# Two-layer graph attention on one Trainium2 chip: the centring of layer 1's W_lin split over ScalarE and VectorE, and a new order at the heads of VectorE's turns 1 and 2

## The chip, the cores and the metric

The kernel runs on the 8 cores of one Trainium2 chip. The 64 graphs of the batch are split 8 to a core, and no core talks to another. Each core has five engines that work side by side and wait for each other by semaphores: TensorE (PE, matrix products), VectorE (DVE), ScalarE (ACT), GpSimd (POOL) and SyncE (SP, which here only issues DMAs). The metric is the device time in microseconds of the slowest core.

## The reference

Every input row is normalised and rectified to h, and two layers of graph attention follow on h. In each layer (H = 384, S = 128 rows to a graph):

```python
m_left = einsum('bsh,oh->bso', h, W_left[l]);  m_right = einsum('bsh,oh->bso', h, W_right[l])
u_left = einsum('bih,bjh->bij', h, m_left) / temper;  u_right = einsum('bih,bjh->bij', h, m_right) / temper
u = u_left * adj_tri + u_left * diag_mask + u_right * swapaxes(adj_tri, 1, 2)
delta_exp_u = exp(u) * adj
attention = delta_exp_u / (sum(delta_exp_u, axis=2, keepdims=True) + 1e-10)
h_lin = einsum('bsh,oh->bso', h, W_lin[l]) + b_lin[l]
ctx = matmul(attention, h_lin)
h = relu(_layer_norm(ctx, ln_a[l], ln_b[l]))
```

The layer norm subtracts the mean over the 384 features. In the last layer the kernel makes that mean zero ahead of time: it subtracts from each row of the turned W_lin[1] (one row holds the weights of one input feature to all 384 outputs) that row's mean, and from b_lin[1] its mean. Then every ctx has the mean zero, and layer 1 needs only a sum of squares. The change concerns this "centring".

## The kernel before, in words

A core holds 8 graphs in two groups of 4. There are four turns: turn 0 is layer 0 of group 0, turn 1 is layer 0 of group 1, turn 2 is layer 1 of group 0, turn 3 (LAST) is layer 1 of group 1. In a turn TensorE computes six "projects" (k = 0 to 5: three blocks of 128 features for the left and three for the right scores, 512 columns each), four "linears" (one for each graph, 384 columns), "scores" (256 columns a product) and "contexts" (the attention times h_lin, 386 or 384 columns). All products are fp32 split in a high and a low half: the high half is a rounded copy (made by ScalarE), the low half is the difference between the full value and the high one (made by VectorE), and three products (high by high, high by low, low by high) are summed. So each result of TensorE goes through ScalarE and then VectorE before the next stage can use its low half, and each weight is split in the same way once.

The order on each engine is written out by hand, and an engine does its list in that order. TensorE's list for turns 1 and 2 is: the six projects, the contexts of the turn before put between them (in turn 1 after projects 1 and 2, in turn 2 inside project 0 and after project 1), then linear 0, scores of graphs 0 and 1, linear 1, scores of graphs 2 and 3, linears 2 and 3. In turn 3 the projects of the first two graphs (256 columns) come first, with the contexts of turn 2 after project 1's high part and after project 3.

Waits that matter here, all TensorE's:

- project k needs the PSUM bank of project k - 3, so it waits until VectorE has made that one's low half (semaphore project_lo);
- the scores need the low halves of projects 3, 4 and 5, one after the other, the last of them with the seventh product;
- a context needs the low half of its h_lin with its second to fifth products (linear_lo); the four contexts of a turn run in two pairs, and a pair is six products;
- linear 0 of turn 2 needs the high half of the centred W_lin[1] with its first product (weight_hi) and the low half with its fourth (weight_lo).

VectorE's list per turn: the statistics of the contexts of the turn before (bn_stats and bn_aggr), the factors from them (GpSimd takes a root between), two of four normalisations (ScalarE does the other two), four block transposes, which release the DMAs that turn the rows round for the next layer (16 moves, 8 on SP's queue and 8 on GpSimd's), and the low halves of the projects between and after these, then the linears and scores.

The centring before the change: VectorE takes the statistics of W_lin[1] (`weight_statistics`, `weight_centre`) in turn 1, GpSimd then subtracts the means in place (`centre_weight`, three instructions of 128x384), ScalarE copies the whole to the high half (`weight`, one instruction of 128x1152) between linears 2 and 3 of turn 1, and GpSimd makes the low half (`weight_low`, one of 128x1152). The bias is centred by VectorE at the head of turn 1 (`bias_centre`, three instructions) and split in halves at the end of turn 1; the halves are used only by one product late in turn 3 (`last_bias`).

## Time and profile before

| what | us |
|---|---|
| median of 3 runs | 121.65 (121.55 to 121.65) |
| the profiled execution, its own time | 121.95 |
| its span on the slowest core (core 6) | 120.2 |
| spans of the 8 cores | 119.4 to 120.2 |
| stretch of the chain that ended last in which only TensorE stands | 67.02 to 113.29 |
| busy: PE, DVE, ACT, POOL | 111.6, 96.5, 61.5, 33.9 |

The profiled execution took 121.95 us, 0.30 us over the median of the unprofiled runs; its span, from the first to the last instruction, leaves 1.75 us of it outside. TensorE is busy in 93% of the span, and its granted clock is full from the start to the last two of forty slices. Its busy time hides short stalls, since the products are pipelined and their ends are modelled: where one group of equal products takes longer than another group with the same count and shape, it stalled in between. Times in the rows are from the start of the span of core 6. Turn 1 runs from about 34 to 61 us, turn 2 to about 86 us, turn 3 from there to the end.

### The profile page before, as it was taken

Reading aid. Unit: us, or ns where it says so; the run is one execution under the profiler, and the core shown is the slowest. Engines: PE = TensorE matmul, PEld = TensorE weight load, DVE = VectorE, ACT = ScalarE, POOL = GpSimd, SP = SyncE. Lnnn points to the kernel's source line nnn. Section 1 sums busy time; section 2 is a strip of 40 time slices with the busy share of each in tenths; the row PEclk is TensorE's granted clock in tenths of the full one; section 3 lists DMA queues with packets and bytes.
Section 4 is the critical chain, followed back from the end, with each engine's and each line's share of the span. In section 5 each row is a group of like instructions: output and inputs, shape, how many; then the busy total and the mean of one; then the engine's idle time right before and its main releaser. Section 6 shows DMA issues by size and latency. Waiting matters only on the chain.

```text
span 120.2 us, 1894 instructions; the slowest of 8 cores (119.4 to 120.2 us)
## 1 busy us (share of the span) xinstructions
PE 111.6 (93%) x651; PEld 100.7 (84%) x651; DVE 96.5 (80%) x227; ACT 61.5 (51%) x130; POOL 33.9 (28%) x53
## 2 busy tenths in 40 slices
PE   6988999999999999999999999999999999999900
PEld 6877988878988888999977788999989999999700
DVE  0667588999776999989698979867699999688791
ACT  4143449495946414425996017319976214643640
POOL 6045000000260623299508030760001300023070
PEclk9999999999999999999999999999999999999985
DMA  3899987999960000064000000360000030300303
GB/s 100 157 248 305 310 146 137 250 155 105 179 220 9 5 0 0 0 140 122 3 0 5 0 0 0 74 172 16 5 3 0 0 131 0 136 0 0 131 3 131
DMA packets 10777, 10.21 MB, mean 85 GB/s; under 512 B 1808, under 2 KB 10512, under 8 KB 10768
## 3 DMA queue, kind: packets, MB, share of 16 engines
q1 hardware_dynamic: 9968, 9.12, 31.6%
q0 software_dynamic: 512, 0.79, 2.7%
q10 hardware_dynamic: 288, 0.20, 0.5%
q8 instruction: 5, 0.08, 0.3%
q14 instruction: 4, 0.03, 0.1%
HBM read 6.95 MB, written 1.57 MB: 71 GB/s over the span
## 4 chain that ended last, share of the span: by engine, by line
PE 57%; DVE 16%; ACT 7%; DMA 7%; SPq 5%; issue 4%; POOL 2%; DVEq 0%; ACTq 0%
PE bank L373 28%; PE bank L440 12%; PE bank L498 9%; DMA x_in<-in_x_dram 5%; PE bank L568 4%; SPq L324 4%; DVE h_lin L956 3%; PE bank L448 2%; PE bank L350 2%; ACT hT_full L691 2%; DMA hT_full<-z_blocks 2%; DVE z_blocks L933 2%; DVE c_bn L1011 2%; DVE nT L945 2%; ACT hT L685 1%
## 5 line engine op out<-in xcount | busy, mean ns | idle before, releaser
L373 PE MATMUL bank<-hT,w 128*128 128x512 f32 (+1 forms) x270 | 53.3, 351 | 0.0
L373 PEld LDWEIGHTS bank<-hT,w 128*128 128x128 f32 x270 | 43.2, 188 | 7.0 <-DVE hT L939 0.6
L697 ACT ACTIVATE nT<-bank 128x512 fp32r<-128x512 f32 (+1 forms) x30 | 15.1, 510 | 17.1 <-PE bank L373 17.0
L440 PE MATMUL bank<-w,hT 128*128 128x384 f32 x117 | 22.1, 337 | 0.0
L440 PEld LDWEIGHTS bank<-w,hT 128*128 128x128 f32 x117 | 20.0, 188 | 0.4 <-ACT hT L649 0.2
L498 PE MATMUL bank<-nT,hT 128*128 128x256 f32 x144 | 18.7, 284 | 0.0
L945 DVE TENSOR_TENSOR nT<-bank,nT 128x512 fp32r<-128x512 f32 (+1 forms) x30 | 16.8, 573 | 1.9 <-ACT nT L697 1.5
L498 PEld LDWEIGHTS bank<-nT,hT 128*128 128x128 f32 x144 | 18.1, 191 | 0.2 <-DVE nT L945 0.2
L1329 POOL TENSOR_TENSOR w<-w_raw,w 128x1152 fp32r<-128x1152 f32 x3 | 8.1, 2700 | 30.3 <-ACT w L641 30.3
L703 ACT ACTIVATE h_lin<-lin_full 128x384 fp32r<-128x384 f32 x15 | 7.6, 520 | 10.6 <-DVE lin_full L951 10.6
L956 DVE TENSOR_TENSOR h_lin<-lin_full,h_lin 128x384 fp32r<-128x384 f32 x15 | 10.4, 699 | 1.6 <-ACT h_lin L703 1.5
L1337 POOL DMA_DIRECT2D hT_full<-z_blocks x16 | 8.9, 566 | 7.9 <-DVE z_blocks L933 7.9
L1342 POOL TENSOR_TENSOR c_root<-c_square,half_pow 128x2 f32<-128x2 f32 (+1 forms) x5 | 3.6, 721 | 26.6 <-ACT hT_full L717 26.6
L568 PE MATMUL bank<-h_lin,expT 128*128 128x386 f32 (+1 forms) x48 | 10.5, 344 | 0.5 <-DVE h_lin L956 0.4
L951 DVE TENSOR_TENSOR lin_full<-bank,bias_row 128x384 f32<-128x384 f32 x15 | 8.2, 551 | 2.7 <-PE bank L440 2.6
L568 PEld LDWEIGHTS bank<-h_lin,expT 128*128 128x128 f32 x48 | 8.3, 188 | 1.8 <-DVE h_lin L956 0.7
L730 ACT ACTIVATE e_full<-u_sum 128x256 f32<-128x256 f32 (+1 forms) x9 | 3.5, 389 | 7.2 <-DVE u_sum L988 7.2
L892 DVE BATCH_NORM_STATS2 x_bn<-x_in 128x6 f32<-128x384 f32 x8 | 4.4, 545 | 3.2 <-DMA x_in<-in_x_dram 3.2
L448 PE MATMUL bank<-w,hT 128*128 128x384 f32 x27 | 5.7, 353 | 0.2 <-ACT hT L649 0.2
L919 DVE SCALAR_TENSOR_TENSOR hT<-bank,hT 128x384 fp32r<-128x384 f32 x8 | 4.3, 553 | 1.9 <-ACT hT L649 1.9
L641 ACT ACTIVATE w<-w_raw 128x1152 fp32r<-128x1152 f32 x5 | 5.7, 1159 | 0.0
L342 PE MATMUL bank<-warm_tile 128*128 128x128 f32 x20 | 4.6, 429 | 1.1 <-DVE warm_tile L1109 1.1
(87 smaller groups left out, 126.2 us busy)
## 6 DMA issues: line engine op xcount, KB each, us to landing
x_in<-in_x_dram SPq DMA_DIRECT2D x8, 192.0 KB, 7.7
w_raw<-in_L_gnn_W_left_dram SPq DMA_DIRECT2D x2, 576.0 KB, 8.2
w_raw<-in_L_gnn_W_right_dram SPq DMA_DIRECT2D x2, 576.0 KB, 11.3
out_dram<-z SPq DMA_DIRECT2D x3, 384.0 KB, 2.7
hT_full<-z_blocks SPq DMA_DIRECT2D x16, 48.0 KB, 2.2
hT_full<-z_blocks POOLq DMA_DIRECT2D x16, 48.0 KB, 2.1
w_raw<-_L_gnn_W_lin_turned_dram SPq DMA_DIRECT2D x3, 192.0 KB, 5.7
w_raw<-_L_gnn_W_lin_turned_dram SPq DMA_DIRECT2D x1, 576.0 KB, 14.8
```

Of the source, the lines that this page charges most:

```text
L373: mm = pe.matmul(project_bank(k, first, end), w[ws][:, layer, m, o, c * 128:(c + 1) * 128], hT[g][hs][:, o, first * S:end * S], start=(ope ...
L440: mm = pe.matmul(linear_bank(t, b)[:, 0:H], hT[g][hs][:, c, b * S:(b + 1) * S], w[ws][:, layer, LIN, c, :], start=(i == 0 and not own_bias ...
L448: return pe.matmul(linear_bank(0, b)[:, 0:H], hT[0][hs][:, c, b * S:(b + 1) * S], w[ws][:, 0, LIN, c, :], start=start, stop=stop)
L498: mm = pe.matmul(score_bank(t, u)[:, (b - first) * 2 * S:(b - first + 1) * 2 * S], hT[group_of(t)][hs][:, c, b * S:(b + 1) * S], nT[ns][:, ...
L568: mm = pe.matmul(context_bank(t, b)[:, 0:wide], expT[es][:, b, :], h_lin[ls][:, b, 0:wide], start=(i == 0), stop=(i == 2))
L697: act.activation(nT[HI][:, c, first:end, m, :], project_bank(k, first, end).rearrange("p (b i) -> p b i", i=S), ACT.Copy).then_inc(project ...
L703: act.activation(h_lin[HI][:, b, 0:H], lin_full[:, b, :], ACT.Copy).then_inc(linear_hi, 1)
L945: dve.tensor_tensor(nT[LO][:, c, first:end, m, :], project_bank(k, first, end).rearrange("p (b i) -> p b i", i=S), nT[HI][:, c, first:end, ...
L951: dve.tensor_tensor(lin_full[:, b, :], linear_bank(t, b)[:, 0:H], bias_row[:, layer_of(t), :], ALU.add).then_inc(linear_full, 1)
L956: dve.tensor_tensor(h_lin[LO][:, b, 0:H], lin_full[:, b, :], h_lin[HI][:, b, 0:H].bitcast(f32), ALU.subtract).then_inc(linear_lo, 1)
L1329: pool.tensor_tensor(w[LO][:, layer, m], w_raw[:, n % RAWS], w[HI][:, layer, m].bitcast(f32), ALU.subtract).then_inc(weight_lo[n], 1)
L1337: pool.dma_start(move_out(side, f), move_in(side, f)).then_inc(z_moved_pool, 16)
```

## The change

1. GpSimd no longer touches W_lin[1]. ScalarE makes the centred high half straight from the raw weights, in three instructions of 128x384 that add the negated row means as a bias (Identity with a per-partition bias), after linear 3 of turn 1 instead of between linears 2 and 3. VectorE makes the low half in three instructions of 128x384 (raw plus negated mean, minus high) in turn 2, after the block transposes and before the low halves of projects 3 to 5. TensorE's linear 0 of turn 2 waits for all three parts of each half.
2. The bias is centred in turn 2 instead of turn 1 (its statistics before the factors of the contexts, the rest after the transposes). Its high half is made by ScalarE after turn 2, its low half by VectorE at the head of turn 3, in front of turn 3's first project low half.
3. At the head of turn 1 VectorE takes the statistics of two of the three blocks of W_lin[1] where the bias was centred, and the low half of project 2 comes after the statistics of contexts 2 and 3 instead of before; the low half of project 3 comes after the transposes instead of before the factors.
4. At the head of turn 2 the low half of project 1 comes after the statistics of contexts 2 and 3, and that of project 2 after the normalisations.

VectorE's list at the head of turn 1 (nT are low halves of projects, c_bn and c_mv the contexts' statistics, w_bn those of W_lin[1]), before:

```order
L945 TENSOR_TENSOR nT<-bank,nT 128x4x128 x2
L1011 BN_STATS c_bn<-bank 128x6 x2
L876 BN_STATS bias_bn<-bias_row 128x6
L878 BN_AGGR bias_mv<-bias_bn 128x2
L880 TENSOR_TENSOR bias_row<-bias_row,bias_mv 128x384
L945 TENSOR_TENSOR nT<-bank,nT 128x4x128
L1011 BN_STATS c_bn<-bank 128x6 x2
L1022 TENSOR_SCALAR c_eps<-bank 128x4
L1031 BN_AGGR c_mv<-c_bn 128x2 x4
L862 BN_STATS w_bn<-w_raw 128x6
```

and in the changed kernel:

```order
L967 TENSOR_TENSOR nT<-bank,nT 128x4x128 x2
L1035 BN_STATS c_bn<-bank 128x6 x2
L876 BN_STATS w_bn<-w_raw 128x6 x2
L1035 BN_STATS c_bn<-bank 128x6 x2
L1046 TENSOR_SCALAR c_eps<-bank 128x4
L1055 BN_AGGR c_mv<-c_bn 128x2 x4
L967 TENSOR_TENSOR nT<-bank,nT 128x4x128
```

The three bias instructions and one nT left the stretch before the contexts' factors, one w_bn moved into it.

VectorE's list in turn 2, from the contexts' moments to the linears, before:

```order
L1022 TENSOR_SCALAR c_eps<-bank 128x4
L1031 BN_AGGR c_mv<-c_bn 128x2 x4
L945 TENSOR_TENSOR nT<-bank,nT 128x4x128
L1046 SCALAR_TENSOR_TENSOR c_den<-c_std,c_eps 128x4
L1049 RECIPROCAL c_inv<-c_den 128x4
L1054 SCALAR_TENSOR_TENSOR c_shift<-c_mv,c_inv 128x4
L1059 TENSOR_SCALAR z<-bank,c_mv,c_inv 128x384 x2
L933 STREAM_TRANSPOSE z_blocks<-z 128x12x32 x4
L945 TENSOR_TENSOR nT<-bank,nT 128x4x128 x3
L951 TENSOR_TENSOR lin_full<-bank,bias_row 128x384
```

and in the changed kernel, from project 1's low half on (bias_bn, bias_mv, bias_row are the bias, w<-w_raw,w_neg,w the low half of W_lin[1]):

```order
L967 TENSOR_TENSOR nT<-bank,nT 128x4x128
L888 BN_STATS bias_bn<-bias_row 128x6
L1070 SCALAR_TENSOR_TENSOR c_den<-c_std,c_eps 128x4
L1073 RECIPROCAL c_inv<-c_den 128x4
L1078 SCALAR_TENSOR_TENSOR c_shift<-c_mv,c_inv 128x4
L1083 TENSOR_SCALAR z<-bank,c_mv,c_inv 128x384 x2
L967 TENSOR_TENSOR nT<-bank,nT 128x4x128
L955 STREAM_TRANSPOSE z_blocks<-z 128x12x32 x4
L894 BN_AGGR bias_mv<-bias_bn 128x2
L896 TENSOR_TENSOR bias_row<-bias_row,bias_mv 128x384
L869 SCALAR_TENSOR_TENSOR w<-w_raw,w_neg,w 128x384 x3
L967 TENSOR_TENSOR nT<-bank,nT 128x4x128 x3
```

Project 2's nT moved from before the factors to behind the normalisations, and five new instructions (two for the bias, three for the weight) stand between the transposes and the last three nT.

VectorE's list where turn 2 ends and turn 3 begins, before:

```order
L939 TENSOR_TENSOR hT<-hT_full,hT 128x4x4x32 x3
L1006 TENSOR_TENSOR expT<-em_full,expT 128x256
L956 TENSOR_TENSOR h_lin<-lin_full,h_lin 128x384 x2
L945 TENSOR_TENSOR nT<-bank,nT 128x2x128 x2
L1022 TENSOR_SCALAR c_eps<-bank 128x2
```

and in the changed kernel:

```order
L1030 TENSOR_TENSOR expT<-em_full,expT 128x256
L980 TENSOR_TENSOR h_lin<-lin_full,h_lin 128x384 x2
L902 TENSOR_TENSOR bias_halves<-bias_row,bias_halves 64x384
L967 TENSOR_TENSOR nT<-bank,nT 128x2x128 x2
L1046 TENSOR_SCALAR c_eps<-bank 128x2
```

The bias's low half (64x384) now stands in front of turn 3's first nT.

The diff:

```diff
--- before.py
+++ after.py
@@ -223,7 +223,6 @@
         centre_stats = sem("centre_stats")
         centre_moments = sem("centre_moments")
         centre_ready = sem("centre_ready")
-        weight_centred = sem("weight_centred")
         bias_stats = sem("bias_stats")
         bias_moments = sem("bias_moments")
         bias_centred = sem("bias_centred")
@@ -249,6 +248,10 @@
         root_set = sem("root_set")
 
         block = ctx.enter_context(nc.Block())
+        def parts(n):
+
+            return CH if WEIGHTS[n] == (CENTRED, LIN) else 1
+
         VECS = 16 * 2
         ROWS = 16 * 3
 
@@ -435,7 +438,7 @@
                     elif t == 0:
                         pe.wait_ge(lin0_lo[2], 1)
                     if b == 0 and n != 0 and (hs, ws) != (LO, HI):
-                        pe.wait_ge((weight_hi, weight_lo)[ws][n], 1)
+                        pe.wait_ge((weight_hi, weight_lo)[ws][n], parts(n))
                     for c in range(CH):
                         mm = pe.matmul(linear_bank(t, b)[:, 0:H], hT[g][hs][:, c, b * S:(b + 1) * S],
                                        w[ws][:, layer, LIN, c, :], start=(i == 0 and not own_bias),
@@ -637,7 +640,11 @@
                 layer, m = WEIGHTS[n]
                 act.wait_ge(raw_loaded[n], 16)
                 if (layer, m) == (CENTRED, LIN):
-                    act.wait_ge(weight_centred, CH)
+                    act.wait_ge(centre_ready, 1)
+                    for c in range(CH):
+                        act.activation(w[HI][:, layer, m, c], w_raw[:, n % RAWS, c], ACT.Identity,
+                                       bias=w_neg[:, c:c + 1]).then_inc(weight_hi[n], 1)
+                    return
                 act.activation(w[HI][:, layer, m], w_raw[:, n % RAWS], ACT.Copy).then_inc(weight_hi[n], 1)
 
             def first_linear_weight(c):
@@ -809,12 +816,11 @@
                     z_moved_full(t - 1, c)
                 exponent_high(t, 1)
                 linear(t, 2)
+                linear(t, 3)
                 if t == 1:
                     weight(len(WEIGHTS) - 1)
-                linear(t, 3)
-                if t == 1:
-                    act.wait_ge(bias_centred, 1)
-                    act.activation(bias_halves[:, :], bias_row[:, LAYERS - 1, :], ACT.Copy).then_inc(bias_hi, 1)
+            act.wait_ge(bias_centred, 1)
+            act.activation(bias_halves[:, :], bias_row[:, LAYERS - 1, :], ACT.Copy).then_inc(bias_hi, 1)
             for k in range(2):
                 context_square(LAST - 1, k)
                 project(LAST, k, 0, 2)
@@ -856,6 +862,14 @@
                 dve.tensor_tensor(w[LO][:, layer, m], w_raw[:, n % RAWS], w[HI][:, layer, m].bitcast(f32),
                                   ALU.subtract).then_inc(weight_lo[n], 1)
 
+            def centred_weight_low(n):
+                layer, m = WEIGHTS[n]
+                for c in range(CH):
+                    dve.wait_ge(weight_hi[n], c + 1)
+                    dve.scalar_tensor_tensor(out=w[LO][:, layer, m, c], in0=w_raw[:, n % RAWS, c],
+                                             scalar=w_neg[:, c:c + 1], in1=w[HI][:, layer, m, c].bitcast(f32),
+                                             op0=ALU.add, op1=ALU.subtract).then_inc(weight_lo[n], 1)
+
             def weight_statistics(n, first, end):
                 dve.wait_ge(raw_loaded[n], 16)
                 for c in range(first, end):
@@ -869,16 +883,24 @@
                 dve.wait_ge(centre_moments, CH)
                 dve.tensor_scalar(w_neg[:, :], w_mv[:, :, 0], -1.0, None, ALU.mult).then_inc(centre_ready, 1)
 
+            def bias_statistics():
+                dve.wait_ge(row_loaded, ROWS)
+                dve.bn_stats(bias_bn[:, :], bias_row[:, CENTRED, :]).then_inc(bias_stats, 1)
+
             def bias_centre():
 
                 own = bias_row[:, CENTRED, :]
-                dve.wait_ge(row_loaded, ROWS)
-                dve.bn_stats(bias_bn[:, :], own).then_inc(bias_stats, 1)
                 dve.wait_ge(bias_stats, 1)
                 dve.bn_aggr(bias_mv[:, :], bias_bn[:, :]).then_inc(bias_moments, 1)
                 dve.wait_ge(bias_moments, 1)
                 dve.tensor_tensor(own, own, bias_mv[:, 0:1].to_broadcast([128, H]),
                                   ALU.subtract).then_inc(bias_centred, 1)
+
+            def bias_low():
+
+                dve.wait_ge(bias_hi, 1)
+                dve.tensor_tensor(bias_halves[64:128, :], bias_row[64:128, LAYERS - 1, :],
+                                  bias_halves[64:128, :].bitcast(f32), ALU.subtract).then_inc(bias_lo, 1)
 
             def first_linear_high(c):
                 dve.wait_ge(lin0_loaded[c], 16)
@@ -947,6 +969,8 @@
                                   nT[HI][:, c, first:end, m, :].bitcast(f32), ALU.subtract).then_inc(project_lo, 1)
 
             def linear_sum(t, b):
+                if (t, b) == (LAST - 1, 0):
+                    dve.wait_ge(bias_centred, 1)
                 dve.wait_ge(linear_mm, GROUP * t + b + 1)
                 dve.tensor_tensor(lin_full[:, b, :], linear_bank(t, b)[:, 0:H], bias_row[:, layer_of(t), :],
                                   ALU.add).then_inc(linear_full, 1)
@@ -1175,34 +1199,37 @@
             choose(1)
 
             for t in range(1, LAST):
-                early = 2 if t == 1 else 1
                 if t == 1:
                     project(t, 0)
                     project(t, 1)
                 context_stats(t - 1, 0)
                 context_stats(t - 1, 1)
                 if t == 1:
-                    bias_centre()
+                    weight_statistics(len(WEIGHTS) - 1, 0, 2)
                 else:
                     project(t, 0)
-                project(t, early)
                 context_stats(t - 1, 2)
                 context_stats(t - 1, 3)
                 context_moments(t - 1, 0, GROUP)
                 if t == 1:
-                    weight_statistics(len(WEIGHTS) - 1, 0, 1)
-                project(t, early + 1)
+                    project(t, 2)
+                else:
+                    project(t, 1)
+                    bias_statistics()
                 context_scale(t - 1, 0, GROUP, t)
                 context_shift(t - 1, 0, GROUP, t)
                 for b in range(2, GROUP):
                     normalise(t - 1, b)
+                if t > 1:
+                    project(t, 2)
                 for b in (2, 3, 0, 1):
                     z_block(t - 1, b)
-                for k in range(early + 2, BLOCKS):
+                if t > 1:
+                    bias_centre()
+                    centred_weight_low(len(WEIGHTS) - 1)
+                for k in range(3, BLOCKS):
                     project(t, k)
                 linear_sum(t, 0)
-                if t == 1:
-                    weight_statistics(len(WEIGHTS) - 1, 1, 2)
                 linear_low(t, 0)
                 score_mask(t, 0)
                 score_add(t, 0)
@@ -1223,12 +1250,9 @@
                 exponent_low(t, 1)
                 linear_low(t, 2)
                 linear_low(t, 3)
-                if t == 1:
-                    dve.wait_ge(bias_hi, 1)
-                    dve.tensor_tensor(bias_halves[64:128, :], bias_row[64:128, LAYERS - 1, :],
-                                      bias_halves[64:128, :].bitcast(f32), ALU.subtract).then_inc(bias_lo, 1)
 
             t = LAST
+            bias_low()
             project(t, 0, 0, 2)
             project(t, 1, 0, 2)
             context_epsilon(t - 1, 0, 2)
@@ -1317,12 +1341,6 @@
                 pool.tensor_tensor(w[LO][:, 0, LIN, c], w_raw[:, 0, c], w[HI][:, 0, LIN, c].bitcast(f32),
                                    ALU.subtract).then_inc(lin0_lo[c], 1)
 
-            def centre_weight(n):
-                pool.wait_ge(centre_ready, 1)
-                for c in range(CH):
-                    pool.tensor_scalar(w_raw[:, n % RAWS, c], w_raw[:, n % RAWS, c], w_neg[:, c:c + 1], None,
-                                       ALU.add).then_inc(weight_centred, 1)
-
             def weight_low(n):
                 layer, m = WEIGHTS[n]
                 pool.wait_ge(weight_hi[n], 1)
@@ -1371,9 +1389,6 @@
             for t in range(LAST - 1):
                 context_std(t, 0, GROUP)
                 z_moves(t)
-                if t == 0:
-                    centre_weight(len(WEIGHTS) - 1)
-                    weight_low(len(WEIGHTS) - 1)
             context_std(LAST - 1, 0, 2)
             context_std(LAST - 1, 2, 4)
             context_std(LAST, 0, 2)
```

## Rows read from the trace of the kernel before

**Rows 1.** Waits of TensorE: engine line, waited for: us in total, times, longest

```profile
PE bank L568 <- DVE h_lin L956: 0.4, 1, 0.4
```

**Rows 2.** Chain that ended last, in order of time: start us, us, what

```profile
67.02 8.38 PE bank L373 x36
```

**Rows 3.** TensorE's timeline, turn 1: start us, us, instruction xcount [idle before]

```profile
42.53 6.46 PE L373 MATMUL bank<-hT,w 128*128 128x512 f32 x27
...
48.82 1.72 PE L440 MATMUL bank<-w,hT 128*128 128x384 f32 x9
...
50.38 2.55 PE L498 MATMUL bank<-nT,hT 128*128 128x256 f32 x18
...
54.33 2.31 PE L498 MATMUL bank<-nT,hT 128*128 128x256 f32 x18
...
65.14 0.87 PE L568 MATMUL bank<-h_lin,expT 128*128 128x386 f32 x4
...
66.40 0.61 PE L568 MATMUL bank<-h_lin,expT 128*128 128x384 f32 x2 [0.40 <-DVE h_lin L956]
```

**Rows 4.** TensorE's timeline, turns 2 and 3

```profile
75.24 1.73 PE L440 MATMUL bank<-w,hT 128*128 128x384 f32 x9
...
88.41 3.01 PE L373 MATMUL bank<-hT,w 128*128 128x256 f32 x24
...
91.26 1.22 PE L568 MATMUL bank<-h_lin,expT 128*128 128x386 f32 x6
```

**Rows 5.** VectorE's timeline, turn 1 and its end

```profile
41.71 1.59 DVE L880 TENSOR_TENSOR bias_row<-bias_row,bias_mv 128x384 f32<-128x384 f32 x1
...
48.07 1.94 DVE L933 STREAM_TRANSPOSE z_blocks<-z 128x384 f32<-128x384 f32 x4
...
49.94 1.25 DVE L945 TENSOR_TENSOR nT<-bank,nT 128x512 fp32r<-128x512 f32 x2
...
63.60 2.74 DVE L956 TENSOR_TENSOR h_lin<-lin_full,h_lin 128x384 fp32r<-128x384 f32 x1 [0.63 <-ACT h_lin L703]
...
66.38 0.56 DVE L1228 TENSOR_TENSOR bias_halves<-bias_row,bias_halves 64x384 fp32r<-64x384 f32 x1
```

**Rows 6.** GpSimd's timeline, turn 1

```profile
63.24 2.69 POOL L1329 TENSOR_TENSOR w<-w_raw,w 128x1152 fp32r<-128x1152 f32 x1 [4.55 <-ACT w L641]
```

**Rows 7.** GpSimd's timeline, turn 2

```profile
75.74 4.41 POOL L1337 DMA_DIRECT2D hT_full<-z_blocks  x8 [3.94 <-DVE z_blocks L933]
```

**Rows 8.** ScalarE's timeline, turn 1

```profile
47.01 1.23 ACT L740 ACTIVATE z<-bank,c_shift,c_inv 128x384 f32<-128x384 f32 x2 [1.59 <-DVE c_shift L1054]
...
62.01 1.15 ACT L641 ACTIVATE w<-w_raw 128x1152 fp32r<-128x1152 f32 x1
```

**Rows 9.** VectorE's timeline, turn 2

```profile
69.23 1.02 DVE L1011 BATCH_NORM_STATS2 c_bn<-bank 128x6 f32<-128x384 f32 x2
...
71.83 0.16 DVE L1046 SCALAR_TENSOR_TENSOR c_den<-c_std,c_eps 128x4 f32<-128x4 f32 x1 [0.59 <-POOL c_std L1346]
...
72.32 1.26 DVE L1059 TENSOR_SCALAR z<-bank,c_mv,c_inv 128x384 f32<-128x384 f32 x2
...
73.49 1.95 DVE L933 STREAM_TRANSPOSE z_blocks<-z 128x384 f32<-128x384 f32 x4
...
75.37 1.85 DVE L945 TENSOR_TENSOR nT<-bank,nT 128x512 fp32r<-128x512 f32 x3
...
78.27 0.56 DVE L956 TENSOR_TENSOR h_lin<-lin_full,h_lin 128x384 fp32r<-128x384 f32 x1 [0.59 <-ACT h_lin L703]
```

**Rows 10.** VectorE's timeline, the turn from 2 to 3

```profile
88.61 1.02 DVE L956 TENSOR_TENSOR h_lin<-lin_full,h_lin 128x384 fp32r<-128x384 f32 x2
...
89.55 0.42 DVE L945 TENSOR_TENSOR nT<-bank,nT 128x256 fp32r<-128x256 f32 x1
...
90.23 0.42 DVE L945 TENSOR_TENSOR nT<-bank,nT 128x256 fp32r<-128x256 f32 x1 [0.27 <-ACT nT L697]
...
92.29 0.62 DVE L1087 SCALAR_TENSOR_TENSOR z<-z,c_inv,b_row 128x384 f32<-128x384 f32 x1
```

## The prediction

> **What bounds the kernel now.** I read the page first, then TensorE's waits, the chain of waits, and the timelines of TensorE, VectorE, GpSimd and ScalarE over turns 1 to 3. The page has TensorE busy for 111.6 of 120.2 us. The chain that ended last is TensorE's own work from 67.02 on [rows 2], with no other engine in it up to 113.29 (table above). So a time saved or lost on VectorE counts only where TensorE's next product is late by it, and after 67 us every such delay, or its removal, goes one for one into the end.
>
> TensorE's waits name one place of interest, 0.4 us for h_lin [rows 1]. The timeline shows more, when equal groups are compared. Two places in turn 1 stall:
>
> Place A, the first scores of turn 1: 18 products took 2.55 us, the next 18 of the same shape 2.31 [rows 3], so 0.24 was lost. The seventh product, which needs project 5's low half, was due at 50.38 + 6 x 0.12 = 51.10 (about 0.17 of a group's duration is the end of its last product and lies beside the next group, so products of this shape start (2.31 - 0.17) / 18 = 0.12 apart; contexts by the same reckoning 0.177, linears 0.174); the low halves of projects 4 and 5 were done at 49.94 + 1.25 = 51.19 [rows 5]. 0.09 late, 0.24 lost.
>
> Place B, the last contexts of layer 0: six products run from 65.14 to 66.40 + 0.61 = 67.01, so 1.87 us, where the same six in turn 3 take 1.22 [rows 3, 4]: 0.65 lost. They wait for the low half of the last h_lin, which took 2.74 us (63.60 to 66.34) [rows 5] while GpSimd's 2.69 us subtraction of W_lin[1] ran from 63.24 [rows 6]; the same instruction takes 0.56 when GpSimd reads nothing [rows 9]. The product was due at 65.14 + 4 x 0.177 = 65.85 and its data came 0.49 late, for 0.65 lost. At both places the price is the lateness plus 0.15. I use that rule for new stalls.
>
> **The change part by part.** The sum is made against the profiled execution (121.95 us).
>
> GpSimd's work on W_lin[1]. Three centrings and the 2.69 us low half go [rows 6]. The low half's going ends place B: VectorE does the last h_lin in about 0.56, by 63.2, 2.6 us before it is due. Gain 0.65. The centrings (around 55 us) go too, which speeds a few VectorE instructions there, with TensorE not waiting for them: nothing.
>
> ScalarE's high half. One copy of 1.15 [rows 8] becomes three of a third of the width. Bounds from below and above: a third of the copy with ScalarE's overlap is about 0.42, a normalisation of the same width with per-partition operands costs 1.23 for two [rows 8], so 0.6 each. It comes to 1.3 to 1.8 us instead of 1.15. It now stands behind both last h_lin instead of between them. It ends at some 63.4, before project 0 of turn 2 is wanted there; the high half is needed at 74. Cost nothing, covered by some 10 us.
> The Trainium skill ("ScalarE: Activation LUTs", What ACT_TABLE_LOAD costs) states about 280 + 0.833 N ns for an ACTIVATE with a pointer bias, with an overlap of 93 ns between neighbours; an estimate by it is 1.6 us for the three, within the bounds, with no change of the sum.
>
> Head of turn 1. Leave: the bias's statistics (a pair of such takes 1.02, rows 9), its aggregate, and a subtraction of 1.59, itself stretched by GpSimd's low half of W_right[1] [rows 5]; about 2.2 us with their overlaps. The low half of project 3 (0.6) goes behind the transposes. Enters: one more bn_stats (0.47) before the statistics of contexts 2 and 3. VectorE then waits for contexts 2 and 3 (TensorE's next group starts at 42.53, rows 3, and their results are there 0.2 later) and for GpSimd's root, and the transposes start at 46.5 instead of 48.07 [rows 5]. They end at 48.4; the low halves of projects 3 and 4 follow to 49.6, and project 5's, whose product is followed by linear 0 at 48.82 [rows 3] and whose high half ScalarE has at 49.6, is done at 50.3. It is due at 51.10, so place A's 0.24 goes, with 0.8 to spare. The moves of the transposed rows start 1.5 us earlier too, which takes a wait off ScalarE, but no product waits for it: nothing.
>
> Sum so far: -0.24 - 0.65 = -0.89. From place B on TensorE is 0.89 earlier, and I place turn 2 against that.
>
> Turn 2's head. The last contexts of layer 0 end at 64.90 + 1.22 = 66.12, and VectorE, no longer late, takes the last statistics at about 66.15 instead of 69.70 (the second of the pair of 69.23) [rows 9]. From that instruction to the first normalisation it was 72.32 - 69.70 = 2.62 us, 0.59 of it idle for GpSimd's root [rows 9], which holds the added bias statistics (0.54). So the normalisations start at 68.77. Then 1.17 (to the transposes, rows 9), the low half of project 2 at 0.62 (1.85 for three), the transposes at 75.37 - 73.49 = 1.88 [rows 9]: 72.44. Now the new work: the bias's aggregate and subtraction 0.21 + 0.47 (unstretched, GpSimd only issues moves then), and three low halves of W_lin[1]. The trace has no such instruction; the nearest is a scalar-tensor-tensor of 128x384 with a per-partition scalar, 0.62, and 0.53 from its start to the next one's [rows 10]; the plain subtraction of that size, 0.56 with 0.47, is the lower bound, and 0.67 by a normalisation's pace the upper. At 0.53 they end at 73.12 + 3 x 0.53 + 0.09 = 74.80 (74.6 to 75.3 by the bounds). TensorE's linear 0 starts at 75.24 - 0.89 = 74.35 [rows 4] and needs them with its fourth product, at 74.35 + 0.52 = 74.87. On time by 0.07. The last three project low halves then end at 74.71 + 1.85 = 76.56 and the seventh product of the scores is due at 74.35 + 1.56 + 0.72 = 76.63: on time by 0.07 again. Two places on the edge. If VectorE is 0.1 later than I have it, each place has a price of 0.15 and a bit, though a stall at the first gives VectorE the room for the second. I put 0.10 (0 to 0.55; with the cover gone altogether the whole chain's lateness).
>
> Turn 3's head. VectorE goes straight from turn 2's last h_lin low half to project 0's low half of turn 3: that ran from 89.55 to 89.97 [rows 10]. TensorE's project 3 of turn 3 needs it, at 91.26 - 9 x 0.119 = 90.19 [rows 4]. 0.22 to spare. In between now stands the bias's low half: 0.56 long [rows 5], 0.47 to 0.56 from start to start. Project 0's low half ends at 90.44 to 90.53, 0.25 to 0.34 late, which costs 0.40 to 0.49; a bound from below is the lateness without the 0.15, 0.25. ScalarE's high half of the bias (0.5) lies in an idle stretch before its squares. VectorE's work up to there hangs on TensorE's last linear of turn 2, so being earlier in turn 1 buys nothing here. Project 1's low half had waited 0.27 for ScalarE [rows 10], which swallows most of the delay behind. I take +0.42.
>
> The end of turn 1 loses the bias's low half (0.56, rows 5), off TensorE's path.
>
> Sum: -0.89 + 0.10 + 0.42 = -0.37. The own time would be 121.58. The profiled execution lies 0.30 above the median of the runs, so in their terms 121.65 - 0.37 = 121.3.
>
> **The rivals.** What a measurement of this kernel can tell from no change is about 0.2%, 0.24 us: faster means under 121.41, slower over 121.89.
>
> Rival 1, turn 2's edge is missed. The two gains and turn 3's stall as above, but the new work in turn 2 is 0.2 to 0.4 us slower than taken, and linear 0 and the scores stall for 0.3 to 0.55 together. Net -0.17 to +0.08: 121.6. For it: both places have 0.07 in hand, out of a chain of a dozen durations. Against: the chain is built of rows of this very stretch.
>
> Rival 2, turn 3's stall is not there (the bias's low half slips into a gap, or the bank's release is later needed than I count). Net -0.8 to -0.9: 120.8. For it: only 0.3 of lateness decides. Against: VectorE is busy from 88.61 to 89.97 without a gap [rows 10].
>
> Rival 3, slower: the new low halves of W_lin[1] on VectorE meet GpSimd's issuing of the eight moves, which follow the transposes at once and last 4.41 us [rows 7], and each new instruction is held for one issue of 0.55, as the h_lin was held by GpSimd's subtraction. The three then end 1.6 us later, at 76.4; linear 0 stalls 1.7: net +1.2, 122.9. It decides once the hold is over 0.6 us in all. For it: the new instructions read two tensors from SBUF, as the held one did. Against: an h_lin low half at 78.27 ran in 0.56 with the moves being issued [rows 7, 9].
> The Trainium skill ("SBUF — State Buffer", Who interferes with whom) states that a VectorE instruction with two SBUF inputs contends only with a GpSimd instruction that reads SBUF, and one in a two-port mode with any; by it this rival is nil, as none of the new ones is a copy or a plain tensor-scalar. The 2.74 us h_lin beside a GpSimd subtraction is the side of the rule that the trace shows.
>
> **How the numbers follow.** The forecast (about 121.3, own range 121.0 to 121.5) has 0.60, rival 1 0.22, rival 2 0.10, rival 3 0.04, something unseen 0.04, half of it slower. Faster: most of the forecast's 0.60 (0.53), rival 2 and the rest 0.01: 0.64. Slower: rival 3, half of the unseen and the tail of rival 1: 0.08. Same: 0.28. The range runs from within rival 2's reach to all of rival 1's likely part: 120.95 to 121.75.
>
> **What would show it.** In the profile of the changed kernel: the last h_lin low half of turn 1 at some 0.56 and no wait of TensorE for it; the first scores of turn 1 at 2.31; place B's six contexts at 1.22. For the losses: in turn 3 the group of 24 products after the contexts, 3.01 before, at 3.4 us; in turn 2 the linear 0 group at 1.73 and the scores at 2.31 where there is no stall, more by the stall's size where there is. GpSimd shows no work on W_lin[1]. I am wrong if turn 3's group stays at 3.0, if turn 2's groups have grown by more than 0.3 together, or if the three new low halves take over 0.7 each.

## The result and the profile after

The changed kernel takes 122.09 us (median of 6 runs, 121.93 to 122.25) against 121.65 before: the ratio is 1.0033, with a 95% interval of 1.0021 to 1.0045. It is slower, by about 0.4 us, where 121.3 was forecast. In a few executions of the kernels below the cores of one die ran at a lower clock (0.82) and the time was some 11 us longer; they are left out of every median here.

| what | before | after |
|---|---|---|
| median, us | 121.65 | 122.09 |
| the profiled execution, own time | 121.95 | 122.25 |
| its span on the slowest core | 120.2 | 120.0 |
| own time less the longest span, profiled execution | 1.75 | 2.25 |
| the same, median of all executions with spans listed | 1.73 (28 of them, taken later) | 2.20 (6) |

The last two lines hold the answer: the span became shorter, as forecast, and the part outside the span became 0.47 us longer, which I had taken as fixed.

First the span. TensorE's timeline of the changed kernel, turn 1 (start us, us, instruction, count; [idle before]):

```profile
50.03 2.31 PE L501 MATMUL bank<-nT,hT 128*128 128x256 f32 x18
...
53.75 2.31 PE L501 MATMUL bank<-nT,hT 128*128 128x256 f32 x18
...
64.55 1.23 PE L571 MATMUL bank<-h_lin,expT 128*128 128x386 f32 x6
```

Both stalls of turn 1 are gone: the first scores take 2.31 us, where they took 2.55, and the six contexts of place B 1.23, where they stretched over 1.87 [rows 3]. From a group's start to the next group's start, place A gave 0.24 us and place B 0.65. The next two groups of turn 2 and the crossing into turn 3:

```profile
74.01 1.77 PE L443 MATMUL bank<-w,hT 128*128 128x384 f32 x9
75.61 2.35 PE L501 MATMUL bank<-nT,hT 128*128 128x256 f32 x18
...
87.26 1.98 PE L376 MATMUL bank<-hT,w 128*128 128x256 f32 x15
89.58 1.30 PE L376 MATMUL bank<-hT,w 128*128 128x256 f32 x9 [0.34 <-DVE nT L967]
```

Linear 0 and the scores of turn 2 are 0.04 longer each than 1.73 and 2.31: the two places on the edge cost 0.08 together. The 24 products of turn 3 that took 3.01 [rows 4] are now two groups with a wait for VectorE between, and last from 87.26 to 90.88, 3.62 us: a new stall of 0.61.

VectorE's timeline of the changed kernel over the same places:

```profile
72.10 0.13 DVE L894 BATCH_NORM_AGGREGATE bias_mv<-bias_bn 128x2 f32<-128x6 f32 x1
72.27 0.56 DVE L896 TENSOR_TENSOR bias_row<-bias_row,bias_mv 128x384 f32<-128x384 f32 x1
72.74 1.67 DVE L869 SCALAR_TENSOR_TENSOR w<-w_raw,w_neg,w 128x384 fp32r<-128x384 f32 x3
74.33 1.88 DVE L967 TENSOR_TENSOR nT<-bank,nT 128x512 fp32r<-128x512 f32 x3
...
87.46 1.02 DVE L980 TENSOR_TENSOR h_lin<-lin_full,h_lin 128x384 fp32r<-128x384 f32 x2
88.51 0.56 DVE L902 TENSOR_TENSOR bias_halves<-bias_row,bias_halves 64x384 fp32r<-64x384 f32 x1
89.10 0.76 DVE L967 TENSOR_TENSOR nT<-bank,nT 128x256 fp32r<-128x256 f32 x2
```

The three new low halves of W_lin[1] take 1.67 us, which is 0.53 from start to start, with GpSimd's moves being issued beside them (from 72.47):

```profile
66.88 1.05 POOL L1364 TENSOR_TENSOR c_std<-c_mv,half_pow 128x4 f32<-128x4 f32 x1 [13.92 <-DVE c_mv L1055]
72.47 4.37 POOL L1355 DMA_DIRECT2D hT_full<-z_blocks  x8 [4.55 <-DVE z_blocks L955]
```

So rival 3 is out: 1.67 us for three is what the same form takes alone [rows 10]. The Trainium skill ("SBUF — State Buffer", Who interferes with whom) has a VectorE instruction with two SBUF inputs contend only with a GpSimd instruction that reads SBUF; the trace agrees, 0.53 a piece beside the issuing of moves here and 2.74 beside a subtraction before [rows 5, 6].

The balance within the span is -0.24 - 0.65 + 0.08 + 0.61 = -0.20 us. In all executions with spans listed, the median over the cores went from 119.6 to 119.45, and that of the longest spans from 120.0 to 119.9.

Then the part outside. The page's list of DMA queues holds the fetches of program code. Of the changed kernel:

```profile
q8 instruction: 5, 0.08, 0.3%
q14 instruction: 3, 0.02, 0.1%
```

The page of before had 5 and 4. The fourth 8 KB fetch of q14 was not saved. In the stretch of 120 to 123 us, behind the span's end at 120.0, the changed kernel's DMA view shows:

```profile
DMA packets 1, 0.01 MB, mean 3 GB/s; under 512 B 0, under 2 KB 0, under 8 KB 0
## 3 DMA queue, kind: packets, MB, share of 16 engines
q14 instruction: 1, 0.01, 0.6%
```

and in the kernel before it lies between 116 and 117 us, in the middle of GpSimd's last work:

```profile
## 3 DMA queue, kind: packets, MB, share of 16 engines
q14 instruction: 1, 0.01, 2.7%
```

On every one of the 8 cores the packet's start is at 115.8 to 116.5 us before and at 120.2 to 121.3 after, 1.0 to 1.3 us behind the end of the span. GpSimd had 68 records in the trace before and has 64 now. That gave theory C, below.

### The profile page after: what moved, and what is told of

It is laid out like the page before. It is cut to its first block, busy times and chain, and to the rows that moved or that the text cites. A ratio compares the mean times of both kernels' runs of the same rounds, so it can differ in the third digit from the quotient of the medians.

```text
span 120.0 us, 1896 instructions; the slowest of 8 cores (119.1 to 120.0 us)
## 1 busy us (share of the span) xinstructions
PE 111.0 (92%) x651; PEld 100.0 (83%) x651; DVE 94.4 (79%) x230; ACT 62.3 (52%) x132; POOL 27.3 (23%) x49
## 4 chain that ended last, share of the span: by engine, by line
PE 81%; DVE 6%; DMA 5%; issue 2%; SPq 1%; POOL 1%; ACT 0%; DVEq 0%; ACTq 0%
PE bank L376 40%; PE bank L443 17%; PE bank L501 14%; PE bank L571 6%; DMA x_in<-in_x_dram 5%; PE bank L451 2%; PE bank L353 2%; DVE hT L961 1%; DVE h_lin L980 1%; SPq L293 1%; SPq L285 1%; DVE bank L1111 1%; DVE x_bn L914 0%; POOL c_root L1360 0%; DVE bank L1100 0%
## 5 line engine op out<-in xcount | busy, mean ns | idle before, releaser
L1347 POOL TENSOR_TENSOR w<-w_raw,w 128x1152 fp32r<-128x1152 f32 x2 | 5.4, 2706 | 25.7 <-ACT w L648 25.7
L980 DVE TENSOR_TENSOR h_lin<-lin_full,h_lin 128x384 fp32r<-128x384 f32 x15 | 8.1, 552 | 1.7 <-ACT h_lin L710 1.7
L1004 DVE COPY_PREDICATED bank<-tri,bank 128x256 f32<-128x256 uint32 (+1 forms) x9 | 3.6, 398 | 2.4 <-PE bank L501 1.3
L1364 POOL TENSOR_TENSOR c_std<-c_mv,half_pow 128x4 f32<-128x4 f32 x2 | 2.1, 1040 | 14.8 <-DVE c_mv L1055 14.8
```

Of the source, the lines that this page charges most:

```text
L980: dve.tensor_tensor(h_lin[LO][:, b, 0:H], lin_full[:, b, :], h_lin[HI][:, b, 0:H].bitcast(f32), ALU.subtract).then_inc(linear_lo, 1)
L1347: pool.tensor_tensor(w[LO][:, layer, m], w_raw[:, n % RAWS], w[HI][:, layer, m].bitcast(f32), ALU.subtract).then_inc(weight_lo[n], 1)
```

## The experiments

Theory C: there is a place in GpSimd's program, at a fixed count of its instructions, whose passing costs a few tenths of a us and goes with a code fetch. Before, GpSimd passed it while it had nothing urgent to do. With four instructions fewer, it lies behind the end of the span, where the end of the program waits for it. Rival S: what grew is due to something else in the program (VectorE's 4 and ScalarE's 2 further records, the semaphore that went), or the outside part scatters. Theory B: the 0.61 of turn 3 is the bias's low half in front of project 0's. Theory P: place B was made by GpSimd's subtraction beside the last h_lin alone. Theory Q, on place A, stands at its run. "Outside" is the own time less the longest span, the median over a kernel's executions.

### The kernel before again

> The kernel before, unchanged, so that its executions list their spans too. Wanted is what lies outside the span: the own time less the longest span. In the profiled execution of before it was 1.75 us, in that of the change 2.25. All theories: time as before (121.6 to 121.7), 1.7 to 1.9 us outside the span. If it is 2.2 here, the outside part scatters by itself and the theories on it fall.

Measured: 121.59 us, ratio 0.9998 (0.9974 to 1.0022), outside 1.76 in 12 executions (1.70 to 1.81). It does not scatter: 28 further executions of the kernel before lie within 1.69 and 1.79, the six of the changed kernel within 2.14 and 2.25.

### The changed kernel with GpSimd's count restored

```diff
                 z_moves(t)
+                if t == 0:
+                    for i in range(4):
+                        pool.memset(pad[:, i:i + 1], 0.0)
```

> The changed kernel with four 128x1 memsets of a spare tile on GpSimd, in its idle stretch of turn 1, so that GpSimd's program is as long as before. Theory C (code fetch): the change took four instructions from GpSimd, so the last block of its code, fetched at 116 us before, is fetched only behind the last instruction of the span, where the end waits for it. Expected: outside part back to 1.7 to 1.9, span as the change's (longest of a core 119.7 to 120.0), time 121.5 to 121.7, 0.45 under the change. Rival S (the longer programs of VectorE, plus 4, and ScalarE, plus 2, or the semaphore that went): outside part stays at 2.2, time stays at 122.1.

Measured: 121.58 us, ratio 0.999 (0.9972 to 1.0008), outside 1.71. Four idle memsets take off 0.51 us, nearly all of it outside the span. VectorE's and ScalarE's programs and the semaphores are those of the change, so rival S falls. The page lists the fourth fetch inside the span again:

```profile
q8 instruction: 5, 0.08, 0.3%
q14 instruction: 4, 0.03, 0.1%
```

### The kernel before with GpSimd's count lowered

```diff
-                pool.memset(lower[:, :], 1.0).then_inc(const_base, 1)
-                pool.memset(half_pow[:, :], 0.5).then_inc(const_base, 1)
-                pool.memset(eps_last[:, :], EPS_SUM * EPS_LN).then_inc(const_base, 1)
-                pool.memset(mean_of_half[:, :].bitcast(f32), 1.0 / 64).then_inc(const_base, 1)
...
             dve.memset(warm_tile[:, :], 0.0).then_inc(warm_ready, 1)
+            dve.wait_ge(const_base, 3)
+            dve.memset(lower[:, :], 1.0).then_inc(const_base, 1)
...
```

> The kernel before with four memsets of constants (lower, half_pow, eps_last, mean_of_half) moved from GpSimd to VectorE's idle start; all else as before. Theory C (the place of GpSimd's last code fetch): the outside part goes from 1.73 to 2.2 us, span as before (longest core about 119.9), time 122.0 to 122.2, slower by 0.4%, with no other trait of the change in it. Rival S (something else of the changed program): outside part 1.73, time 121.6 to 121.7.

Measured: 122.06 us, ratio 1.0047 (1.003 to 1.0064), outside 2.22, span as before (the cores' median is 119.55). Moving four memsets of constants off GpSimd, with not one instruction on the path changed, costs as much as the whole change did. The page lists one fetch less here too:

```profile
q14 instruction: 3, 0.02, 0.1%
```

The four memsets went to VectorE, so by itself this run doesn't tell four fewer on GpSimd from four more on VectorE; the run before it does, where VectorE's list stayed as it was in the changed kernel.

### One and two instructions more

The same edit as above with one memset, and with two.

> The changed kernel with one memset more on GpSimd instead of four. Theory C: the fetch is tied to a place in GpSimd's code, so it moves by whole instructions. 64 records on GpSimd gave 2.20 us outside the span, 68 gave 1.73; at 65 the fetch either is still behind the end (2.2) or starts at the end barrier (1.8 to 2.2). A step, not a quarter of the difference, is what the theory wants.

> The changed kernel with two memsets more on GpSimd. With one more the pause lay between GpSimd's two end-barrier records (0.44 us apart instead of 0.08, on every core), inside the span. Theory C: the costly place lies behind GpSimd's 64th record of the trace. With 66 records it lies ahead of both end-barrier records, in GpSimd's wait of over 2 us for the last output, and is hidden: barrier records 0.08 apart, outside part 1.73, time 121.5 to 121.7. Rival: the cost goes down with each instruction added, then something of it (0.1 to 0.3) is still there.

Measured with one: 121.86 us, ratio 1.0039 (1.002 to 1.0059), but outside 1.76. The cost has moved into the span. GpSimd's last two records are those of the barrier at the end; on all 8 cores they lie 0.44 us apart, where they lie 0.08 to 0.09 apart in every other kernel here, and the last records of the other engines but TensorE stand behind the second. Measured with two: 121.59 us, ratio 1.0005 (0.9984 to 1.0026), outside 1.74, the barrier records 0.085 apart again. None of the cost shows in the time.

| GpSimd's records | kernels | where the 64th record stands | outside, us | seen in the span |
|---|---|---|---|---|
| 64 | the change, with the bias moved, and before less four | it is the last | 2.20, 2.20, 2.22 | nothing |
| 65 | change plus one | between the two of the end barrier | 1.76 | 0.36 in the barrier |
| 66 | change plus two | ahead of the barrier and of the wait for the last output | 1.74 | nothing |
| 68 | before, change plus four | in GpSimd's last work | 1.73, 1.71 | nothing |

The kernels further below with 68 or 69 records have 1.72 to 1.76 outside as well. It is a step, and it follows the count and nothing else that was varied. So theory C stands in this form: the passage from GpSimd's 64th to its 65th record of the trace (the trace leaves some of its instructions out, so 64 is this kernel's number) costs 0.36 to 0.47 us where the engine has neither a wait nor work of its own there. With 66 records it falls into the wait for the last output. With 68 it falls between GpSimd's last two instructions on z, which start 0.55 us apart whether it lies between them or not. What it waits for is less clear than where. In the 65-record kernel the q14 packet starts 1.1 to 1.4 us behind the first of the two barrier records on every core, after the pause is over, so it need not be the data that GpSimd paused for; in the 66-record kernel it starts 0.0 to 0.4 us ahead of that record. The place is shown, and that the fetch goes with it; that the fetch makes the pause is not shown.

### The bias moved away from the head of turn 3

```diff
                 linear(t, 0)
+                if t == LAST - 1:
+                    act.wait_ge(bias_centred, 1)
+                    act.activation(bias_halves[:, :], bias_row[:, LAYERS - 1, :], ACT.Copy).then_inc(bias_hi, 1)
...
                 score_add(t, 1)
+                if t == LAST - 1:
+                    bias_low()
                 linear_sum(t, 2)
...
             t = LAST
-            bias_low()
```

> The changed kernel with the bias's low half taken from the head of turn 3 into VectorE's wait of some 0.67 us ahead of linear 2's sum in turn 2, and its high half on ScalarE behind linear 0 of turn 2. Theory B: the 0.60 us stall of TensorE ahead of project 3 of turn 3 goes, span 0.6 shorter than the change's (longest core 119.1 to 119.4), time 121.4 to 121.6. Rival: the stall only moves (turn 2's last linear sum and with it the low halves of h come later), time 121.9 to 122.2. Theory C adds that the outside part stays at 2.2.

Measured: 121.33 us, ratio 0.9966 (0.995 to 0.9982), the cores' median span 118.8 instead of 119.45, outside 2.20. TensorE's timeline in this kernel:

```profile
87.34 3.00 PE L376 MATMUL bank<-hT,w 128*128 128x256 f32 x24
```

The 24 products are one group again, in 3.00 us. Theory B holds: the cores' median span is 0.65 shorter, with what lies outside as it was. VectorE's timeline in this kernel shows where the bias's low half went:

```profile
82.26 0.42 DVE L1013 TENSOR_TENSOR u_sum<-bank,adj_in 128x256 f32<-128x256 f32 x1
82.72 0.56 DVE L903 TENSOR_TENSOR bias_halves<-bias_row,bias_halves 64x384 fp32r<-64x384 f32 x1
83.36 0.56 DVE L976 TENSOR_TENSOR lin_full<-bank,bias_row 128x384 f32<-128x384 f32 x1
```

It starts only behind the end of its forerunner (82.26 + 0.42 = 82.68). Its follower, the sum of linear 2, was not held up by it: it starts 1.76 us behind the start of TensorE's linears 2 and 3 (81.60 here), as in the changed kernel, where VectorE waited for them (83.28 and 81.52):

```profile
81.60 3.29 PE L443 MATMUL bank<-w,hT 128*128 128x384 f32 x18
```

```profile
83.28 0.56 DVE L975 TENSOR_TENSOR lin_full<-bank,bias_row 128x384 f32<-128x384 f32 x1 [0.67 <-PE bank L443]
```

So the bias's low half costs nothing in that wait. (The first line is of this kernel, the second of the changed one.)

### Both edits

> Both edits. Theories B and C together: time 121.65 - 0.92 (the two stalls of turn 1) = 120.7 to 120.9. If either falls, 121.1 to 121.6.

Measured: 121.00 us, ratio 0.9952 (0.9936 to 0.9968), the cores' median span 118.8, outside 1.72. The effects of B and C add up. Against the forecast of 120.7 to 120.9 that is 0.1 high; the median of the longest spans was 119.3 in five executions, 0.2 over the 119.1 of the kernel without the memsets, with the same stalls in the trace.

### Place B by itself

The kernel before, with the low half of W_lin[1] held back on GpSimd:

```diff
                     centre_weight(len(WEIGHTS) - 1)
+                    pool.wait_ge(linear_lo, 2 * GROUP)
                     weight_low(len(WEIGHTS) - 1)
```

and the bias's low half taken from the end of turn 1 and put between the low halves of projects 1 and 2 of turn 2.

> The kernel before with GpSimd's low half of W_lin[1] held back until VectorE has made turn 1's last h_lin low half, and the bias's low half put behind project 0's low half in turn 2, so that it isn't held in its turn. Theory P (GpSimd's reading holds VectorE's two-input instruction, and that alone makes place B's stall): the last h_lin low half takes 0.56, place B's six contexts 1.22, span 0.65 shorter, time 121.0 to 121.1, outside part 1.73 to 1.8. Rival: another holder (the bias's halves, ScalarE's order between linears 2 and 3), then 0 to 0.3 shorter.

Measured: 121.16 us, ratio 0.9966 (0.9946 to 0.9986), outside 1.75, the cores' median span 118.95 instead of 119.5. That is 0.55 of the 0.65 that was expected, and the time lies just above the forecast. The wait as VectorE's and TensorE's timelines show it:

```profile
63.21 0.56 DVE L956 TENSOR_TENSOR h_lin<-lin_full,h_lin 128x384 fp32r<-128x384 f32 x1 [0.63 <-ACT h_lin L703]
```

```profile
49.77 2.58 PE L498 MATMUL bank<-nT,hT 128*128 128x256 f32 x18
...
61.84 3.07 PE L373 MATMUL bank<-hT,w 128*128 128x512 f32 x12 [0.19 <-DVE hT L939]
64.74 1.24 PE L568 MATMUL bank<-h_lin,expT 128*128 128x386 f32 x6
```

Theory P holds: GpSimd's 2.69 us subtraction still runs, from 63.86, just behind the h_lin, the h_lin takes 0.56 instead of 2.74, and place B is 1.24. The bias's low half stood behind that h_lin in VectorE's list, so its move doesn't explain this. Whether it is the subtraction's reading that holds VectorE, or its writing, this run doesn't tell. Place A is still there (2.58). With these two small edits the kernel before gains 0.45 us, where the whole change costs 0.44.

### Place A: the bias or the order

Theory Q: place A was made by the bias's three instructions at the head of turn 1 alone, and the new order there isn't needed. The run is the changed kernel with GpSimd plus 4 and, in turn 1, the low halves of projects 2 and 3 where they had been.

> The changed kernel with GpSimd plus 4, and in turn 1 the low halves of projects 2 and 3 back in their old places (ahead of the statistics of contexts 2 and 3, and ahead of the factors). Theory Q: place A (0.24 us at the first scores of turn 1) was made by the bias's 2.2 us at the head alone, so the first scores still take 2.31 us and the time stays at the 121.6 of the run with GpSimd plus 4. VectorE then waits for project 3's high half ahead of the factors, the transposes start about 1 us later and project 5's low half is done 0.2 us ahead of its use. Rival R: the new order is needed too, the scores take 2.5 us again, span and time 0.25 longer (121.8 to 121.9).

Measured: 121.47 us, ratio 0.9982 (0.9959 to 1.0004), the cores' median span 119.45 as in the change. TensorE's timeline and VectorE's in this kernel:

```profile
49.85 2.31 PE L502 MATMUL bank<-nT,hT 128*128 128x256 f32 x18
```

```profile
44.93 0.69 DVE L968 TENSOR_TENSOR nT<-bank,nT 128x512 fp32r<-128x512 f32 x1 [1.11 <-ACT nT L705]
...
47.19 1.95 DVE L956 STREAM_TRANSPOSE z_blocks<-z 128x384 f32<-128x384 f32 x4
49.06 1.25 DVE L968 TENSOR_TENSOR nT<-bank,nT 128x512 fp32r<-128x512 f32 x2
```

Theory Q holds. The transposes start 1.0 us later than in the changed kernel (47.19 against 46.17, the cores' starts differ little) and no product waits for it: the low halves of projects 4 and 5 are done at 49.06 + 1.25 = 50.31, and the seventh product of the scores is due at 49.85 + 0.72 = 50.57. The bias's going from the head of turn 1 ended place A, and the new order there brought nothing.

### A version that beats both

Both edits above, and two on VectorE: the first low half of h ahead of the last linear sum in turns 1 and 2, where VectorE waited 0.67 us for that linear, and the bias's statistics and aggregate one waiting stretch earlier. The edit of the low half of h:

```diff
+                z_moved_low(t - 1, 0)
                 linear_sum(t, 3)
-                for c in range(CH):
+                for c in range(1, CH):
                     z_moved_low(t - 1, c)
```

> The changed kernel with the bias moved and GpSimd plus 4 (as in the run of both edits), and two more edits on VectorE: in turns 1 and 2 the first of the three low halves of h stands ahead of the last linear sum instead of behind it, and the bias's statistics and moments in turn 2 stand one waiting stretch earlier. Theory: the two stalls ahead of the low projects (0.25 each, in turns 2 and 3) go, and the 0.05 each at turn 2's linear 0 and scores; time 121.05 - 0.6 = 120.4 to 120.6. Rival: the last linear sum, 0.1 to 0.6 later, delays the last h_lin or the low halves of turn 3's projects and gives it back: 121.0.

Measured: 120.19 us, ratio 0.989 (0.9872 to 0.9907), the cores' median span 118.2, outside 1.76. TensorE's timeline in this kernel:

```profile
61.52 2.96 PE L377 MATMUL bank<-hT,w 128*128 128x512 f32 x12
...
73.80 1.73 PE L444 MATMUL bank<-w,hT 128*128 128x384 f32 x9
75.36 2.31 PE L502 MATMUL bank<-nT,hT 128*128 128x256 f32 x18
...
85.76 1.22 PE L572 MATMUL bank<-h_lin,expT 128*128 128x386 f32 x6
86.82 2.99 PE L377 MATMUL bank<-hT,w 128*128 128x256 f32 x24
```

The contexts of turn 2 start 1.06 us ahead of the next group, where it was 1.21 before and 1.20 in the change (86.05 to 87.26), and turn 2's linear 0 and scores are at 1.73 and 2.31. The same place at the end of turn 1 had a stall too: in the kernel before the twelve products between the contexts took

```profile
62.23 3.07 PE L373 MATMUL bank<-hT,w 128*128 128x512 f32 x12
```

and the contexts ahead of them started 1.23 us before them; here it is 2.96 and 1.07. Between 34 and 92 us no group of products takes longer than its equals any more. The time is 1.4 us under the kernel before, and 0.2 us under the forecast of 120.4 to 120.6: from the run of both edits the cores' median span fell by the 0.6 that was expected, the time by 0.8, over five executions there and four here. The two edits on VectorE were not run apart.

## Why the prediction was wrong

Point by point, in the prediction's own order:

- Place A (-0.24) and place B (-0.65): right in place, cause and size (-0.24 and -0.65). The run with the low half held back shows B by itself; the run with the old order shows that of the head's two edits only the bias's leaving was needed for A.
- The transposes of turn 1 "start at 46.5 instead of 48.07": 46.17 in a trace whose turn 1 runs 0.3 earlier; right.
- ScalarE's three parts: 1.62 us, within 1.3 to 1.8, and hidden. By the Trainium skill ("ScalarE: Activation LUTs", What ACT_TABLE_LOAD costs) the estimate was 1.6.
- Turn 2's head, +0.10: right in size, 0.08, but not by the working. The new low halves took 0.53 each and rival 1 did not come. Both places came out on time by the working's own reckoning: W_lin[1]'s low half was ready at 72.74 + 1.67 = 74.41, 0.12 ahead of the fourth product (74.53), and the projects' at 74.33 + 1.88 = 76.21, 0.12 ahead of the seventh (76.33). Each still lost 0.04. So the price does not set in only where a product is late: lateness plus 0.15, with a lateness of -0.12, gives 0.03. By that reading, the 0.07 in hand that the prediction had would have cost 0.08 at each place, and its 0.10 was a weighing of no stall against a larger one. In the last kernel above W_lin[1]'s low half was ready 0.34 ahead and nothing was lost.
- Turn 3's head, +0.42: the mechanism was right and the term too small; it was 0.61, beyond the 0.49 that was its upper bound. I had taken the bias's low half at 0.47 to 0.56 from start to start. It took 0.70: from its forerunner's start at 87.93 (the second of the pair at 87.46) to the next low half's start at 89.10 is 1.17, where it was 0.47. This instruction over 64 partitions did not overlap its neighbours on either side; whether that is due to its 64 partitions, its start at partition 64 or something else was not tried. The row to see it in stood there: the h_lin ended at 63.60 + 2.74 = 66.34 and the bias's low half started at 66.38 [rows 5], not 0.08 ahead of that end as its neighbours do. The rule "lateness plus 0.15" came near: due at 89.09 (0.12 behind the start of the fifteenth product, 88.97), ready at 89.52, so 0.43 late, and 0.61 lost.
- The step that failed: "the own time would be 121.58", which sets the end as the span's change and nothing else. The time outside the span went from 1.73 to 2.20. I had listed that the change takes four instructions from GpSimd, priced their time on the engine and not their count. This term alone, 0.47, is larger than my whole forecast of -0.37 and turns its sign; without it the time would have been 122.09 - 0.47 = 121.62, within the range. None of the rivals held it; what was "unseen" had 0.04.

The sum with measured terms: -0.24 - 0.65 + 0.08 + 0.61 + 0.47 = +0.27; measured were +0.44 in the first comparison. The rest, 0.2 us, is the size by which the medians of longest spans differ from one set of executions to the next (119.8 to 120.0 for the kernel before), so I leave it open whether it has a cause.

## What to carry to other kernels

Compare the own time less the longest span before any story about the inside: where it moved, the cause is at the ends. For a change of some tenths of a us, count the instructions of each engine, as well as their time, and see in the trace where the code fetches fall; here four idle instructions were worth 0.4 to 0.5 us either way, enough to mask what an edit does to the span. On a path bound by one engine, compare its groups of equal products: a product that came late cost its lateness plus 0.14 to 0.18 us at each of the three places here, and one whose data came 0.12 us ahead of it still cost 0.04.

## What the hardware showed that I had not expected

GpSimd's program has a place, behind its 64th record in this kernel, whose passing costs 0.36 us in the end barrier (0.44 instead of 0.08 between two records, on 8 cores of 8) or 0.47 outside the span, and nothing where the engine waits or works anyway. An 8 KB fetch of code moves with it; which of the two causes the other is open. The VectorE instruction over 64 partitions kept no overlap with its neighbours and took 0.70 us of VectorE's time for 0.56 of duration. A product whose data was ready 0.12 us ahead of it was still 0.04 late at the next.
